# A two-layer cross-attention kernel: small tasks given other steps, and a value bias folded into an output bias

### What does this kernel compute?

```python
x = x + xattn0(layernorm(x), ctx)                    # no q, k, v bias; output bias bo
x = x + layernorm(layernorm(x)) * ln_g + ln_b        # ffn0 with no token routed
Q = layernorm(x) @ w_q.T + b_q;  K = ctx @ w_k.T + b_k;  V = ctx @ w_v.T + b_v
attn = softmax(where(mask == 0, -inf, Q @ K.T / sqrt(8)))
x = x + (attn @ V) @ w_o.T + b_o
h = bit_linear(layernorm(x), w1)                     # rows quantized to 8 bits, weights to -1, 0, 1
h = silu(depthwise_conv1d(h, conv_w, conv_b))
x = x + bit_linear(h, w2)
```

### What does the change do?

The table gets other steps for small tasks. In the diff `s` is the step at which a block's preparation begins, 28 before its first step, and `e` the step after its last. Of the first layer, for blocks 2 and 4, the norm, the transposition of x, and the projections and scratch transfers of K and Q come later. The steps behind a block's attention come from `CHAIN`; only the entry for blocks other than 0 and 4 of the first layer differs from before. The network's steps come from `FFN`: those of blocks 3 and 5 are longer, those of the last two blocks (`near`) are as before. ScalarE's tanh gets a task of its own name.

The second layer's value bias is no longer added to V by matmuls with a selecting matrix `first_row`. As the weights of the softmax sum to one, `b_v` reaches the output as `b_v @ w_o.T`; a task `fold_bv` adds this once to the row of the output bias.

```diff
+CHAIN = {
+    0: (1, 1.5, 3, 4, 5, 6, 8, 9, 11, 12, 13, 14),
+    1: (1, 2, 4, 5.5, 6, 7.5, 8, 9.5, 11.5, 13, 15, 16.5),
+    3: (1, 1.5, 3, 4, 5, 6) + 6 * (0,),
+}
...
+FFN = {
+    3: ffn_steps(7.5, [("round_x", 0, 8.5), ("back_x", 0, 9.5), ("xq_t", 0, 10.5), ("spread_scale", 0, 11)], (12.5, 13.5), (14.5, 15.5),
+                 (15, 16, 17, 18), (18.5, 20.5), (19.5, 21.5), (24, 25), (25, 26), 26.5, 28, (29, 29.5), 31),
+    5: ffn_steps(7, [("round_x", 0, 8), ("back_x", 0, 8.5), ("xq_t", 0, 10), ("spread_scale", 0, 10.5)], (11.5, 12), (12.5, 13),
+                 (12.5, 13.5, 14, 15), (14.5, 16), (15.5, 16.5), (18, 18.5), (18.5, 19), 19.5, 20.5, (21.5, 22), 23),
+    NB - 2: near(4),
+    NB - 1: near(0),
 }
...
-            add(s + (1 if k > 1 else 0.5), "norm", k, 0)
+            add(s + (2 if k > 1 else 0.5), "norm", k, 0)
...
-            add(s + 2.5, "x_t", k, 0)
-        add(s + 3, "write_k" if k >= EXPANDED else "move_k", k, 0)
+            add(s + (4 if k > 1 else 2.5), "x_t", k, 0)
+        add(s + (4.5 if k > 1 else 3), "write_k" if k >= EXPANDED else "move_k", k, 0)
         if layer == 0:
-            add(s + 3.5, "proj_q", k, 0)
-            add(s + 3.5, "split_q", k, 0)
-            add(s + 4, "write_q" if k >= EXPANDED else "move_q", k, 0)
+            q = s + (5.5 if k > 1 else 3.5)
+            add(q, "proj_q", k, 0)
+            add(q, "split_q", k, 0)
+            add(q + (2 if k > 1 else 0.5), "write_q" if k >= EXPANDED else "move_q", k, 0)
...
-            add(max(s + 6, free) if k > 1 else -4.5, "read_k", k, 0)
+            add(max(s + 6.5, free) if k > 1 else -4.5, "read_k", k, 0)
             if layer == 0:
-                add(max(s + 7, free) if k > 1 else -4, "read_q", k, 0)
+                add(max(s + 9, free) if k > 1 else -4, "read_q", k, 0)
...
-            add(e + 15, "write_q", k1, 0)
-            add(max(e + 17, free), "read_q", k1, 0)
...
+            add(proj_q + (1 if k in (0, 4) else 2.5), "write_q", k1, 0)
+            add(max(proj_q + (3 if k in (0, 4) else 4), free), "read_q", k1, 0)
...
+    add(12.5, "widen_bv", 0, 0)
+    add(14, "fold_bv", 0, 0)
...
+                    elif kind == "widen_bv":
+                        dve.wait_ge(small_in, 48)
+                        dve.wait_ge(ones_set, 2)
+                        nc.vector.tensor_scalar(v_bias[:, :], ones[:, :], cols_sb[:, 2:3], None, ALU.mult).then_inc(v_bias_set, 1)
+                    elif kind == "fold_bv":
+                        dve.wait_ge(filled, JOB[task] + 1)
+                        nc.vector.tensor_tensor(rows_sb[:, BO1, :], rows_sb[:, BO1, :], side[:, 0:D], ALU.add).then_inc(emptied[bank], 1)
...
-                    if layer == 1:
-                        grouped(side[:, 0:S].rearrange("p (i d) -> p i d", i=2), first_row[:, :],
-                                rows_sb[:, BV1:BV1 + 1, :].broadcast_to([128, 2, D]), start=True, stop=False)
                     for i in range(2):
                         kt = 2 * t + i
                         ins = grouped(side[:, 128 * i:128 * i + 128], ctx_sb[:, b, 128 * kt:128 * kt + 128],
-                                      proj[:, 4 * layer + 2, :], start=layer == 0, stop=layer == 0 or i == 1)
+                                      proj[:, 4 * layer + 2, :], start=True, stop=True)
+                elif kind == "fold_bv":
+                    pe.wait_ge(v_bias_set, 1)
+                    ins = grouped(side[:, 0:D], v_bias[:, :], proj[:, 7, :], start=True, stop=True)
```

More of the change, by code:

```diff
@@ L42, with ffn_steps, near @@
 NP = 4
+CHAIN = {
[3 more added lines that the diff above has]
+}
+def ffn_steps(max_x, xq, up, tap, conv, tanh, silu, hid, max_h, scale, round_1, hq, down):
+    return ([("max_x", 0, max_x)] + xq + [("up", t, s) for t, s in enumerate(up)] + [("tap", t, s) for t, s in enumerate(tap)]
+            + [("conv", c, s) for c, s in enumerate(conv)] + [("tanh", t, s) for t, s in enumerate(tanh)]
+            + [("silu", t, s) for t, s in enumerate(silu)] + [("hid_t", t, s) for t, s in enumerate(hid)]
+            + [("max_h", t, s) for t, s in enumerate(max_h)] + [("scale_h", 0, scale), ("round_h", 0, scale), ("round_h", 1, round_1)]
+            + [("hq_t", t, s) for t, s in enumerate(hq)] + [("down", 0, down), ("store", 0, down + 0.5)])
+def near(late):
+    return ffn_steps(7, [("round_x", 0, 7.5), ("spread_scale", 0, 8), ("xq_t", 0, 8.5)], (9.5, 10), (10, 10.5),
+                     (10.5, 11, 11.5, 12), (12, 13), (12, 13), (14 + late, 14.5 + late), (14.5 + late, 15 + late),
+                     15.5 + 1.5 * late, 16 + 1.5 * late, (16.5 + 1.5 * late, 17 + 1.5 * late), 29.5 if late else 18)
+FFN = {
[5 more added lines that the diff above has]
+    NB - 1: near(0),
+}
 def schedule():
@@ L83, in schedule @@
         if k >= EXPANDED:
-            add(max(s + 6, free) if k > 1 else -4.5, "read_k", k, 0)
+            add(max(s + 6.5, free) if k > 1 else -4.5, "read_k", k, 0)
             if layer == 0:
-                add(max(s + 7, free) if k > 1 else -4, "read_q", k, 0)
+                add(max(s + 9, free) if k > 1 else -4, "read_q", k, 0)
         e = PER_BLOCK * (k + 1)
[L88 to L93, removed]
+        steps = CHAIN[3 if layer else 0 if k in (0, 4) else 1]
+        (out0, out1, heads, proj, stats1, norm1, stats2, norm2, stats_q, norm_q, x_q, proj_q) = [e + n for n in steps]
+        add(out0, "out_t", k, 0)
+        add(out1, "out_t", k, 1)
+        add(heads, "heads_t", k, 0)
+        add(proj, "proj_o", k, 0)
+        add(stats1, "stats", k, 1)
+        add(norm1, "norm", k, 1)
         if layer == 0:
@@ L97, in schedule @@
             free = PER_BLOCK * (old + 1) if old is not None else -99
[L98 to L105, removed]
-            add(e + 15, "write_q", k1, 0)
-            add(max(e + 17, free), "read_q", k1, 0)
-        else:
[L109 to L138, removed]
@@ new lines, in schedule @@
+            add(stats2, "stats", k, 2)
+            add(norm2, "norm", k, 2)
+            add(stats_q, "stats", k1, 0)
+            add(norm_q, "norm", k1, 0)
+            add(x_q, "x_t", k1, 0)
+            add(proj_q, "proj_q", k1, 0)
+            add(proj_q, "split_q", k1, 0)
+            add(proj_q, "add_bo", k1, 0)
+            add(proj_q + (1 if k in (0, 4) else 2.5), "write_q", k1, 0)
+            add(max(proj_q + (3 if k in (0, 4) else 4), free), "read_q", k1, 0)
+        else:
+            for name, t, step in FFN[k]:
+                add(e + step, name, k, t)
+                if name == "max_x" and k >= NB - 2:
+                    add(e + step, "back_x", k, 0)
@@ L160 @@
 JOBS = ("proj_k", "x_t", "proj_q", "proj_v", "out_t", "heads_t", "proj_o", "xq_t", "spread_scale", "up",
-        "hid_t", "hq_t", "down", "max_t", "weight_mean")
+        "hid_t", "hq_t", "down", "max_t", "weight_mean", "fold_bv")
 JOB = {task: n for n, task in enumerate(t for t in ORDER if t[0] in JOBS)}
@@ L173, in build @@
     X = mybir.AxisListType.X
-    BO0, GAMMA, BETA, BO1, BV1 = range(5)
+    BO0, GAMMA, BETA, BO1 = range(4)
     k_scratch = nc.dram_tensor("k_scratch", [NB, 6, 128, SK], bf16).ap()
@@ L191, in build @@
         proj = sb("proj", [128, 8, D])
-        rows_sb = sb("rows_sb", [128, 5, D])
-        cols_sb = sb("cols_sb", [128, 2])
+        rows_sb = sb("rows_sb", [128, 4, D])
+        cols_sb = sb("cols_sb", [128, 3])
         mask_i = sb("mask_i", [128, QT, SK], i32)
@@ L202, in build @@
         ones = sb("ones", [128, 128])
-        first_row = sb("first_row", [128, 128])
+        v_bias = sb("v_bias", [128, 128])
         zeros16 = sb("zeros16", [H, S], bf16)
@@ L312, in build @@
         mask_set = sem("mask_set")
+        v_bias_set = sem("v_bias_set")
         w_summed, w_mean_set, w_quant = sem("w_summed"), sem("w_mean_set"), sem("w_quant")
@@ L481, in _ @@
             nc.gpsimd.memset(neghalf[:, :], -0.5).then_inc(ones_set, 1)
-            nc.gpsimd.memset(first_row[:, :], 0.0).then_inc(ones_set, 1)
-            pool.wait_ge(ones_set, 3)
-            nc.gpsimd.memset(first_row[0:1, :], 1.0).then_inc(ones_set, 1)
             for i in range(2):
@@ L492, in _ @@
             pool.wait_ge(id_set, 1)
-            pool.wait_ge(ones_set, 4)
+            pool.wait_ge(ones_set, 2)
             nc.gpsimd.memset(qst[0][:, :, :].rearrange("p h c -> p (h c)").bitcast(f32), 0.0).then_inc(slot_set[0], 1)
@@ L566, in _ @@
                         pool.wait_ge(norm_done, NTH[("norm", k, 0)] + 1)
+                        if layer == 1:
+                            wait_emptied(pool, ("fold_bv", 0, 0))
                         bo = rows_sb[:, (BO0, BO1)[layer]:(BO0, BO1)[layer] + 1, :].broadcast_to([128, QT, D])
@@ L672, in _ @@
                                                  scale=conv_sb[:, c, 1:2]).then_inc(tapped, 1)
-                    elif kind == "silu":
+                    elif kind == "tanh":
                         act.wait_ge(conved, 2 * NTH[task] + 2)
@@ L949, in job @@
                         pe.wait_ge(proj_in[1], 16)
```

(12 more changed lines are left out.)

### Where does the old version spend its time?

One profiled execution on the slowest core, in us unless ns is written; L12 is line 12 of the kernel. 1 busy time (PEld: TensorE's weight loads), 2 busy tenths in 40 slices (PEclk: granted clock), 3 DMA queues, 4 the chain that ended last, 5 costly groups with the idle time before them and its releaser, 6 DMA issues.

```text
span 333.9 us, 14761 instructions
## 1 busy us (share of the span) xinstructions
PE 272.4 (82%) x6274; PEld 186.9 (56%) x6274; DVE 255.9 (77%) x683; ACT 218.1 (65%) x457; POOL 102.0 (31%) x220
## 2 busy tenths in 40 slices
PE   3229899889998989999888689999999689877432
PEld 1103367566665657797656366797776366544221
DVE  5218999999987887877797977878789986463773
ACT  3004398669787876867686756867667685795453
POOL 6837836005433942452150100453110100100100
PEclk9999799999999999999999979999999999999755
DMA  4625895600621473043307100043300000000000
GB/s 131 162 74 163 172 283 175 116 4 20 168 76 36 145 148 99 5 124 72 102 2 177 17 2 21 4 140 56 99 4 3 3 2 20 4 2 3 2 16 18
DMA packets 20375, 23.98 MB, mean 72 GB/s; under 512 B 2358, under 2 KB 17622, under 8 KB 19542
## 3 DMA queue, kind: packets, MB, share of 16 engines
q1 hardware_dynamic: 19484, 22.31, 25.9%
q10 hardware_dynamic: 826, 0.72, 0.8%
HBM read 13.44 MB, written 9.37 MB: 68 GB/s over the span
## 4 chain that ended last, share of the span: by engine, by line
PE 57%; DVE 17%; issue 7%; ACT 6%; POOL 5%; DMA 5%; ACTq 1%; SPq 0%; DVEq 0%; POOLq 0%
PE st L874 18%; PE pv L928 14%; PE sm L874 11%; PE side L874 10%; DVE masked L708 4%; DMA qst<-q_scratch 3%; DVE row_max L705 2%; ACT probs L580 2%; PE side L1017 2%; DVE y L836 1%; ACTq L356 1%; ACT o_raw L587 1%; DMA q_scratch<-q_parts 1%; DMA ctx_sb<-ctxT 1%; DVE y L843 1%
## 5 line engine op out<-in xcount | busy, mean ns | idle before, releaser
L580 ACT ACTIVATE probs<-st 128x512 f32<-128x512 f32 x256 | 149.0, 595 | 50.7 <-PE st L874 48.6
L874 PE MATMUL sm<-kst,qst 128*32 128x512 bf16 x1024 | 113.5, 392 | 19.6 <-DMA qst<-q_scratch 13.3
L874 PE MATMUL st<-qst,kst 128*32 128x256 bf16 x2048 | 113.0, 275 | 0.8 <-ACT probs L580 0.8
L708 DVE CUSTOM_DVE_ANT_0 masked<-sm,mask_max 128x512 bf16<-128x512 f32 x128 | 85.5, 686 | 21.0 <-PE sm L874 19.9
L705 DVE TENSOR_REDUCE row_max<-sm 128x1 f32<-128x512 f32 x128 | 82.2, 684 | 23.4 <-PE sm L874 21.8
L874 PEld LDWEIGHTS st<-qst,kst 128*32 128x32 bf16 x2048 | 69.7, 97 | 31.8 <-ACT probs L580 4.1
L928 PE MATMUL pv<-probs,vst 128*32 128x256 f32 x1024 | 84.1, 384 | 2.5 <-ACT o_raw L587 2.0
L874 PE MATMUL st<-mask_exp,id 128*32 128x512 bf16 x512 | 56.8, 380 | 1.8 <-ACT probs L580 1.8
L874 PEld LDWEIGHTS sm<-kst,qst 128*32 128x32 bf16 x1024 | 37.9, 98 | 28.3 <-DMA qst<-q_scratch 14.1
L928 PEld LDWEIGHTS pv<-probs,vst 128*32 128x32 f32 x1024 | 35.1, 110 | 13.9 <-ACT o_raw L587 6.6
L547 POOL CAST max_parts<-row_max 128x8 bf16<-128x8 f32 x32 | 6.5, 202 | 106.5 <-DVE row_max L708 81.9
(11 more groups left out here) (121 smaller groups left out, 344.7 us busy)
## 6 DMA issues: line engine op xcount, KB each, us to landing
kst<-k_scratch SPq DMA_DIRECT2D x14, 384.0 KB, 5.9
k_scratch<-k_parts SPq DMA_DIRECT2D x7, 384.0 KB, 2.9
qst<-q_scratch SPq DMA_DIRECT2D x14, 192.0 KB, 6.2
k_scratch<-k_parts SPq DMA_DIRECT2D x7, 256.0 KB, 2.9
q_scratch<-q_parts SPq DMA_DIRECT2D x7, 192.0 KB
k_scratch<-k_parts SPq DMA_DIRECT2D x10, 128.0 KB, 3.0
q_scratch<-q_parts SPq DMA_DIRECT2D x7, 128.0 KB
ctx_sb<-ctxT SPq DMA_DIRECT2D x2, 256.0 KB, 3.0
```

What stands on the lines that cost most here:

```text
L580: nc.scalar.activation(probs[step % NP][:, 2 * odd:2 * odd + 2, :], st[half % NST][:, :, :], ACT.Exp, scale=SCALES[layer]).then_inc(exp_do ...
L708: nc.vector.tensor_tensor_reduce(masked[:, n % 2, :], sm[count % NSM][:, :], mask_max[:, n // HG, :], 1.0, MASK_EXP, ALU.add, ALU.max, m_o ...
L874: ins = nc.tensor.matmul(out[c:c + 32], lhsT[:, c:c + 32], rhs, start=start, stop=stop)
```

### What were the times without the change?

| quantity | value |
|---|---|
| median of 3 runs | 334.96 us (333.62 to 335.23) |
| profiled execution, its own time | 335.67 us |
| its span | 333.9 us |
| TensorE matmul busy | 272.4 us (82%) |
| VectorE busy | 255.9 us (77%) |
| ScalarE busy | 218.1 us (65%) |
| GpSimd busy | 102.0 us (31%) |
| DMA moved | 23.98 MB |

### Did it help?

Faster: a run takes 3.9% less time than it did.

The kernel after takes 323.37 us, median of 4 runs (321.08 to 324.29), against 335.1 us (333.62 to 337.1) for the kernel before. The ratio is 0.9607, with a 95% interval of 0.956 to 0.9654: 13.2 us of 335.1, or 11.6 to 14.7; the medians differ by 11.7 us. The profiled execution took 324.29 us; its span is 322.4 us.

What follows compares the result with a forecast made beforehand. The prediction took TensorE to bound most of the 128-step loop from about 45 to 300 us. It summed 335 - 4 (bias matmuls) - 3 (spread networks) = 328 us, between 322.5 and 333 us.

Steps and rivals of the forecast that it cites:

- the size of the spread: Networks of the first two second-layer blocks, spread over more steps: 3 of 11 us of TensorE idle time taken back.
- The bias term: Second-layer V projections: 64 bias matmuls go, about 6 us of TensorE time, counted as 4 us gained.
- The strongest way to the other side: SyncE's queue: waits delay row maxima or expanded Q, 6 to 8 us, ending near 337 us; slower had chance 0.07.
- The tail: End of the kernel, where TensorE is little used: the last two networks keep their places, so it should stay.

### Why the forecast had the direction and missed the size

The forecast was 328 us, between 322.5 and 333 us: 4 us from the bias matmuls and 3 us from spreading two networks. Measured was 323.37 us, 13.2 us less than before by the ratio of 0.9607 (0.956 to 0.9654); 335.1 us times that ratio is 321.9 us, just under the range.

**Main cause.** The largest part of the gain comes from the network of block 3, whose small tasks no longer stand close together. That part alone, put into the kernel before, took 327.44 us against 336.36 beside it (ratio 0.981, interval 0.9715 to 0.9905), 6.4 us by the ratio and 9.5 us in its trace. A unit is four steps of the loop, counted from 0. In the five units 16 to 20 (steps 65 to 84), where that network ran, the traces show 12.4 us won by the whole change and 11.9 us by this part alone.

In this kernel each engine takes its work in one fixed order. Before, TensorE was idle 8.98 us in those units, and its timeline names a wait for nearly all of it: 6.51 us for results of VectorE (2.13 for the scales of the network's input, `back_diag`, 2.12 for row maxima, 0.91 for the silu, 0.82 for `h_q`, the hidden values rounded, 0.53 for `hid`, the hidden values themselves) and 2.13 us for ScalarE. The two longest (start, duration, line, output<-inputs, idle before and releaser):

```profile
176.31 0.64 PE L874 MATMUL side<-back_diag,ones 128*32 128x256 f32 x8 [2.13 <-DVE back_diag L821]
...
190.96 0.40 PE L874 MATMUL sm<-kst,qst 128*32 128x512 bf16 x4 [1.51 <-DVE row_max L708]
```

In the same units of the kernel after it names one wait, 0.95 us, for a transfer. The order on VectorE shows where the waits come from. Before, VectorE had a piece of the convolution (two instructions) between any two row maxima from 184 to 190 us. Its timeline there (start, duration, line, output<-inputs):

```profile
184.11 0.48 DVE L836 SCALAR_TENSOR_TENSOR y<-hid,conv_sb,y 128x256 f32<-128x256 f32 x1
184.63 0.48 DVE L838 SCALAR_TENSOR_TENSOR y<-hid,conv_sb,y 128x256 f32<-128x256 f32 x1
185.03 0.68 DVE L708 CUSTOM_DVE_ANT_0 masked<-sm,mask_max 128x512 bf16<-128x512 f32 x1
...
185.64 0.48 DVE L836 SCALAR_TENSOR_TENSOR y<-hid,conv_sb,y 128x256 f32<-128x256 f32 x1
186.15 0.48 DVE L838 SCALAR_TENSOR_TENSOR y<-hid,conv_sb,y 128x256 f32<-128x256 f32 x1
186.56 0.68 DVE L708 CUSTOM_DVE_ANT_0 masked<-sm,mask_max 128x512 bf16<-128x512 f32 x1
```

One row maximum comes every 1.53 us (185.03 and 186.56 us), where in the kernel after they follow each other in 0.61 us (the first two rows of the next timeline), and the kernel has only three banks for scores that wait for a maximum (`NSM = 3`). So TensorE waits, and with it everything behind it in its order: scores of the next steps, weighted sums, the network itself. In the kernel after, two row maxima stand between two pieces of the convolution:

```profile
186.12 0.69 DVE L720 CUSTOM_DVE_ANT_0 masked<-sm,mask_max 128x512 bf16<-128x512 f32 x1
...
186.73 0.69 DVE L720 CUSTOM_DVE_ANT_0 masked<-sm,mask_max 128x512 bf16<-128x512 f32 x1
...
187.34 0.48 DVE L855 SCALAR_TENSOR_TENSOR y<-hid,conv_sb,y 128x256 f32<-128x256 f32 x1
187.86 0.48 DVE L857 SCALAR_TENSOR_TENSOR y<-hid,conv_sb,y 128x256 f32<-128x256 f32 x1
188.56 0.69 DVE L720 CUSTOM_DVE_ANT_0 masked<-sm,mask_max 128x512 bf16<-128x512 f32 x1 [0.22 <-PE sm L893]
...
189.61 0.69 DVE L720 CUSTOM_DVE_ANT_0 masked<-sm,mask_max 128x512 bf16<-128x512 f32 x1 [0.35 <-issue]
...
190.23 0.48 DVE L855 SCALAR_TENSOR_TENSOR y<-hid,conv_sb,y 128x256 f32<-128x256 f32 x1
```

**Where the forecast failed: the size of the spread.** It read idle time of TensorE off two windows for the first network (2.34 and 4.16 us) and two for the second, 11 us, and took back 3, "as the same VectorE work remains and must fit between the row maxima". That TensorE waits there for VectorE was right; the size was not: the first network's spread alone is worth 6.4 us by its ratio (3.2 to 9.6), the second's some 2.25 us in the traces. Three things were wrong with that term.

- VectorE had room. Over the five units its share of the time rose from 82% to 95%, and some of its work went into the units behind, whose lengths grew by 2.5 us in all. The share of 82% hid a burst at 98% (7.85 of the 8 us from 184 to 192 us) with VectorE itself waiting behind it (busy 2.54 of the next 4 us). TensorE's idle time in the five units fell from 8.98 to 1.34 us.
- The windows ended at 195 us. The stall went on: units 19 and 20 took 13.45 and 10.33 us, up to 211 us.
- The half clock was in the rows and not priced. The window of 180 to 195 us had a granted clock of 0.93; cut finer, TensorE ran at 0.50 from 194 to 196 us; from 188 to 192 us, before the clock fell, it was busy 1.74 of 4 us. Over unit 19 the mean was 0.87, so 0.13 x 13.45 = 1.7 us of full speed were lost at most. The Trainium skill, page "TensorE: Matmul & The Clock Gate", section "What's actually happening", describes such a gate: two levels, set by how busy the engine has recently been. The trace agrees, with 0.50 behind the stall, and 1.00 in the trace of the kernel in which only the part behind the silu was spread and TensorE was busy 2.49 us of the same 4.

Spreading only the part up to the silu gave 329.02 us (ratio 0.9797, 0.973 to 0.9865), spreading only what stands behind it 332.84 us (0.9925, 0.9888 to 0.9961); in the traces 6.6 and 3.0 us, together about the 9.5 us of both. So the part up to the silu, with VectorE's burst, is the larger one, and the close chain of dependent tasks behind it the smaller. The network of block 5 is worth 2.25 us by the units around it (25 to 29), also in a kernel in which the network of block 3 stood as before; it was not run alone.

**The bias term had the right size, in part by luck.** Forecast 4 us, measured 3.5 us with the bias folded and nothing else (331.26 us, ratio 0.9895, 0.9847 to 0.9943). The forecast took 0.74 us for 8 of these matmuls, 1.5 us for the 16 of one V projection, straight off the loop where TensorE is fully busy, and less at 178 to 181 us, where it also waits. In the trace each of the four units with such a V projection became 0.76 to 0.87 us shorter, the one at 178 to 182 us too (0.86 us). From 135 to 150 us the 16 matmuls were busy 1.40 us, and the unit there won 0.86 us: the matmuls behind them start before they end (at 181.97 us, where bias matmuls run to 182.15 us), which accounts for a part of the difference. So less came off where TensorE is full than forecast, and no less where it waits; the two misses offset each other in the sum.

**The strongest way to the other side did not come at its size.** It was that spread work and later scratch writes put waits into SyncE's queue, 6 to 8 us in all. The first layer's new steps alone gave a ratio of 1.0014 (0.9965 to 1.0064). Behind the start, two waits on transfers stand in TensorE's timeline of the kernel after:

```profile
104.27 0.40 PE L893 MATMUL sm<-kst,qst 128*32 128x512 bf16 x4 [1.99 <-DMA qst<-q_scratch]
...
187.68 0.40 PE L893 MATMUL st<-mask_exp,id 128*32 128x512 bf16 x4 [0.95 <-DMA qst<-max_rows]
```

The first, for block 3's Q, was 1.06 us in the kernel before; a stretch of granted clock 0.59 (105 to 109 us) follows it in this execution, and the two units there take 10.08 and 8.06 us instead of 8.71 and 7.18. With the first layer's new steps alone these units take 8.34 and 7.19 us, and in the kernel after with only the network of block 3 put back, which has the same steps up to there, 8.71 and 7.19 us (a wait of 1.48 us and no lower clock). So another execution of the same steps went without this loss of 2.25 us. With the second wait it is about 3 us here.

**The tail stayed**, as forecast: 29.8 us from the last unit to the end, before and after.

The parts don't add up to the whole: 6.4 + 3.5 us by their ratios, and 13.2 us together. The network of block 5 explains some 2 of the missing 3 us; the rest is within the intervals. What the network of block 3 is worth beside the other parts stays open in the times: with it alone put back, the kernel after took 330.0 to 330.15 us in three runs and 324.95 us in a fourth, against 323.37 us.

### What carries over to other kernels?

Where engines walk one fixed order, price a cluster of small tasks by the lengths of the loop's own steps around it, not by the idle share of a window: compare the slowest steps (here 13.45 us for four) with the common ones (7 to 9), over the whole length of the disturbance. A second engine at 82% over a stretch may be at 98% in a burst that holds up the first; spreading its tasks over more steps pays when later steps have room (here they gave back 2.5 of the 12.4 us). Look for a lowered clock behind each stall, as it makes the stall cost more than its waits (here at most 1.7 us).

### What did the runs show of the hardware that was not expected?

In the kernel before, the lower clock came without any long single wait close ahead of it: the longest from 188 to 192 us was 1.51 us, and TensorE was busy 1.74 of those 4 us. A wait of 2.13 us at 174 us in the same trace was not followed by it, and in two of the other four traces with that wait it was. The Trainium skill's page "TensorE: Matmul & The Clock Gate", section "The mechanism" of the part on packing small matmuls, says that matmuls start and end in order, "strict FIFO, no reordering"; the trace agrees, as no matmul started during that 1.51 us wait.

A transfer of 4 KB took long beside large ones. In the chain of waits of the kernel after, the row maxima of one unit (start, length, what) took

```profile
181.77 5.86 DMA qst<-max_rows
```

from issue to landing, behind two reads of K from scratch issued from 180.94 us on, while 126 GB/s (180 to 184 us) and then 79 GB/s (184 to 188 us) of transfers ran; it is what TensorE's wait of 0.95 us at 187.68 us was for.
